# Moving VectorE's last output of an image, and its completion, ahead of two products of the next image

## The chip, the cores and the metric

One core of a Trainium2 chip runs the program. The metric is the device time of one execution in microseconds (us), as the median of several runs; lower is better. The program works on 32 images one after the other in four stages. The change touches the second stage, which samples each image at shifted positions.

## The reference, cut to what matters

The input is 32 images of 56x56 pixels and 64 channels in fp32. Four blocks follow each other, each added to its own input: window attention, a deformable sampling, a branch convolution and a vector quantisation. The sampling block, on the group-normalised image, is:

```
offsets = conv3x3(x, kernel) + bias          # two shifts for every channel and pixel
coords  = clip(offsets + grid, 0, size - 1)
lt, rb  = floor(coords), ceil(coords)
frac    = coords - lt
vals_t  = vals_lt + (vals_rt - vals_lt) * frac[..., 0]
vals_b  = vals_lb + (vals_rb - vals_lb) * frac[..., 0]
mapped  = vals_t + (vals_b - vals_t) * frac[..., 1]
x = x + mapped
```

## The kernel before

The function `deform` is the sampling stage. An image lies over 128 partitions: 64 channels times an upper and a lower half of 28 rows. Each half is cut into four chunks (c = 0 to 3) of seven rows, 392 pixels. Shifts of up to two pixels, which is what the data mostly holds, are computed without a gather: the sample is a sum over differences of neighbouring pixels, weighted by tent functions of the shift. An image whose shifts reach farther is computed again by `clip_all` and `sample_far`, behind a branch in `complete`.

Each engine has its own program, and semaphores order them; each engine works its own list strictly in the order written. For a chunk the work is:

- ScalarE (`shares`, L936) makes the tent weights `wt`; `middle` (L930) copies one row sum out of PSUM; `offsets` (L914) takes the convolution's result for the next image out of PSUM into `u`, and `sample_input` (L903) and `conv_input` (L892) scale the images to come.
- GpSimd (`differences`, L992) makes `dy`, `dx` and `dxy`, whose larger part falls at the start of an image.
- VectorE makes five products of differences and weights (`products`, L1090, j = 0 to 4, called P0 to P4 below), and weighs four row sums (`weigh`, L1098, W0 to W3). W2 and W3 of a chunk are done during the next chunk, behind its P0 and P1. `output` (L1110) adds the image to the finished sample, in two halves, and takes its statistics; it also is done a chunk later. `complete` (L1174), once an image, reads two flags into registers, branches over the far code, and gathers the statistics (L1183), which raises the semaphore `s_x2`.
- TensorE sums the products into five rows (`row_sum`, L814, R0 to R4, lines 810 and 811), sums the weighted rows of the chunk before (`finish`, L824, called behind R1), and convolves for the images ahead (`convolve`, L784, line 781).

The waits that matter around chunk 0 of image m are these. R3 waits for W0 and R4 for W1 (L863). `finish` waits for W3 of the chunk before and raises `s_fin`, for which `output` waits. Behind R4 of chunk 0 TensorE convolves for the second chunk of image m + 1 (L875); this waits for `offsets(m + 1, ..., 0)` of ScalarE, since both use the same PSUM banks, and that waits for `s_x2` of image m - 1 (L917), because it overwrites `u` of that image. The sync queue also waits for `s_x2`, stores the image, and loads `raw` for the next one (L751 to L757).

The 32 images run as a first pair, a loop of 14 pairs and a last pair. So each engine branches back once in two images, ahead of an even image. "Odd" and "even" below are the image in whose chunk 0 the completion of the one before is done.

Of the kernel before, what the change touches and what calls it, by code (L numbers as in the profile page):

```python
# [582 lines left out]
def deform(nc, A, S):  # L583
# [13 lines left out]
    with ExitStack() as ctx:  # L597
# [50 lines left out]
        def slot(bank):  # L648

            return ps[:, bank:bank + 2, 0:HC]  # L650

        def columns(t):

            return t.rearrange("p (y s x) -> p s y x", s=2, x=XW)

        def sums(t):
            return t.rearrange("p s (y x) -> p s y x", x=XW)
# [32 lines left out]
        def wait(eng, s, value):  # L690

            if type(value) is not int or value > 0:
                eng.wait_ge(s, value)
# [324 lines left out]
        def _(dve):  # L1018
# [27 lines left out]
            def clip(m, p):  # L1046

                uy, ux = u[:, p, 0, :].rearrange("p (y s x) -> p y s x", s=2, x=XW), shifts(p)[1]
                dve.wait_ge(s_off, 8 * (m + 1))
                dve.tensor_tensor(uy[:, 0:R], uy[:, 0:R], row_lo[:, :, 0:R].rearrange("p s y -> p y s").unsqueeze(3).to_broadcast([P, R, 2, XW]), ALU.max)  # L1050
                dve.tensor_tensor(uy[:, HR - R:HR], uy[:, HR - R:HR], row_hi[:, :, HR - R:HR].rearrange("p s y -> p y s").unsqueeze(3).to_broadcast([P, R, 2, XW]), ALU.min)
                dve.tensor_tensor(ux[:, :, 0:R], ux[:, :, 0:R], col_lo[:, 0:R].unsqueeze(1).to_broadcast([P, HR, R]), ALU.max)
                dve.tensor_tensor(ux[:, :, W - R:W], ux[:, :, W - R:W], col_hi[:, W - R:W].unsqueeze(1).to_broadcast([P, HR, R]), ALU.min)
                dve.drain().then_inc(s_u, 1)

            def clip_all(p):

                uy, ux = shifts(p)
                right = u[:, p, 0, :].rearrange("p (y s x) -> p s y x", s=2, x=XW)[:, 1]
                held = spare[:, 0:2].rearrange("p k (y x) -> p (k y) x", x=XW)  # L1060
                for h in range(2):
                    dve.tensor_copy(held[C * h:C * h + C], right[C - C * h:P - C * h])
                dve.drain()
                dve.tensor_copy(right, held)
                dve.drain()
                for op, ry, cx in ((ALU.max, row_lo, col_lo), (ALU.min, row_hi, col_hi)):
                    dve.tensor_tensor(uy, uy, ry[:, 0, :].unsqueeze(2).to_broadcast([P, HR, W]), op)
                    dve.tensor_tensor(ux, ux, cx[:].unsqueeze(1).to_broadcast([P, HR, W]), op)
                    dve.drain()

            def farthest(m, p):

                dve.tensor_reduce(far[:], u[:, p, :, :].rearrange("p k j -> p (k j)"), AX.X, ALU.max,
                                  apply_absolute_value=True)
                dve.drain()
                dve.tensor_scalar(fard[:], ident[:], far[:, 0:1], None, ALU.mult).then_inc(s_far, 1)

            def reaches(m, p):
                dve.wait_ge(s_all, m + 1)
                dve.tensor_reduce(farm[:], ps[:, 6:8, LC:LC + C], AX.XY, ALU.max).then_inc(s_read, 1)  # L1080
                dve.drain()
                dve.tensor_scalar(reach[:, p], farm[:], 1.0, float(W), ALU.add, ALU.min)
                dve.tensor_scalar(over[:], farm[:], float(R), None, ALU.is_gt)
                dve.drain()
                dve.tensor_copy(reachf[:, p], reach[:, p])
                dve.tensor_copy(isfar[:, p], over[:])
                dve.drain()
                dve.tensor_copy(reach[:, p], reachf[:, p])

            def products(m, p, c, j):  # L1090
                N = CH * m + c
                wait(dve, s_sum, 5 * N + j - 3)
                x = dxy[:, RC * c + j - 1:RC * c + j - 1 + RC, :] if j else dx[:, RC * c:RC * c + RC, :]
                taps = bass.AP(tensor=x.tensor, offset=x.offset, ap=[x.ap[0], [1, T], [WD, RC], [1, W]])
                dve.tensor_tensor(terms[:, (5 * c + j) % 4].rearrange("p t (y x) -> p t y x", x=W), taps,  # L1095
                                  wt[:, c % 2, 1].rearrange("p t (y x) -> p t y x", x=W), ALU.mult).then_inc(s_prod, 1)

            def weigh(N4, c, j):  # L1098

                N = N4 + c  # L1100
                dve.wait_ge(s_sum, 5 * N + j + 2)
                if j == 0:
                    wait(dve, s_fin, N - 1)
                dve.tensor_tensor(columns(rows[:, c % 2, j, :]), sums(slot(2 + 2 * ((5 * c + j + 1) % 2))), columns(wt[:, c % 2, 0, j, :]),  # L1104
                                  ALU.mult).then_inc(s_row, 1)

            def image(c):
                return raw[:].rearrange("c (y x) -> c y x", x=FR)[:, MG + RC * c:MG + RC * (c + 1), 0:W]

            def output(m, p, c, stored):  # L1110
                out = x2o[:, LC * c:LC * (c + 1)]
                if c == 0:
                    dve.wait_ge(s_raw, 48 * (m + 1))
                    if stored is not None:
                        dve.wait_ge(*stored)
                dve.wait_ge(s_fin, CH * m + c + 1)
                for s in range(2):
                    dve.scalar_tensor_tensor(out=columns(out)[:, s], in0=image(c)[:, :, XW * s:XW * s + XW], scalar=res[:, p, 0:1],
                                             in1=sums(slot(6))[:, s], op0=ALU.mult, op1=ALU.add).then_inc(s_out, 1)
                dve.drain()  # L1120
                dve.bn_stats(st6[:, c, :], out)
# [52 lines left out]
            def complete(m, p):  # L1174
                n = dve.value_load(reach[0:1, p, 0:1], min_val=0, max_val=W)
                is_far = dve.value_load(isfar[0:1, p, 0:1], min_val=0, max_val=1)
                with dve.If(is_far > 0):
                    dve.drain()
                    clip_all(p)
                    for c in range(CH):  # L1180
                        sample_far(p, c, n)
                dve.drain()
                dve.bn_aggr(mv2[:, p, :], st6[:].rearrange("p a b -> p (a b)")).then_inc(s_x2, 1)  # L1183
# [3 lines left out]
            def stored(i, p, first):  # L1187

                if first and p == 0:
                    return None  # L1190
                return (s_st[1 - p], 48 * (i + p))

            def body(i, first, last):
                for p in range(2):
                    m = 2 * i + p
                    start = first and p == 0
                    for c in range(CH):
                        before, N4 = (c - 1, CH * m) if c else (3, CH * m - CH)
                        if c < 2:
                            dve.wait_ge(s_pl, 2 * m + c + 1)  # L1200
                        dve.wait_ge(s_wt, CH * m + c + 1)
                        products(m, p, c, 0)
                        if not (start and c == 0):
                            weigh(N4, before, 2)
                        products(m, p, c, 1)
                        if not (start and c == 0):
                            weigh(N4, before, 3)
                        if c == 2:
                            reaches(m, p)
                        products(m, p, c, 2)  # L1210
                        if c == 1:
                            farthest(m, p)
                        if c == CH - 1 and not (last and p == 1):
                            clip(m + 1, 1 - p)
                        products(m, p, c, 3)
                        weigh(CH * m, c, 0)
                        products(m, p, c, 4)
                        weigh(CH * m, c, 1)
                        if c > 0:
                            output(m, p, c - 1, stored(i, p, first))  # L1220
                        elif not start:
                            output(m - 1, 1 - p, 3, None)
                            complete(m - 1, 1 - p)

            pairs(dve, body)
            weigh(CH * (B - 1), 3, 2)
            weigh(CH * (B - 1), 3, 3)
# [946 lines left out]
```

## Time and profile before

| | us |
|---|---|
| median of 3 runs | 6892.59 |
| their lowest and highest | 6881.88, 6893.65 |
| the profiled execution, its own time | 6905.38 |
| its span in the trace | 6903.6 |
| sampling stage, about | 2235 to 4675 of the span |
| TensorE busy, VectorE busy, over the span | 5670.0, 5010.6 |

The profiled execution is another one than the three runs: its own time is 12.8 us above their median. In the trace a start is counted from the begin of the span. An idle time in brackets stands ahead of the instruction, with what ended it. "issue" is time in which the engine waited for nothing that the profile shows.

### The profile page before, as it was taken

The page shows a single profiled execution, that of the slowest core. Times are in us where ns is not written, and L with a number is a line of the kernel's source. Part 1 is how long each engine was busy: PE and PEld are TensorE (multiplying, and loading weights), DVE is VectorE, ACT ScalarE, POOL GpSimd, SP SyncE. Part 2 cuts the span into 40 slices and gives each one's busy share as a digit, 9 for nine tenths or more (in the row PEclk, how much of TensorE's full clock was granted, in tenths as well). Part 3 has the DMA queues.
Part 4 walks back from the last instruction along what each step waited for, and adds up shares of the span by engine and source line. Part 5 has one row for each costly group of instructions (what it writes and reads, how often), then busy time and mean ns, then how long its engine had stood idle before and what let it go on. Part 6 is the DMA issues. An engine that isn't in the chain of part 4 may idle for free. (4 is left out here: it accounts for less than half of the span.)

```text
span 6903.6 us, 240594 instructions
## 1 busy us (share of the span) xinstructions
PE 5670.0 (82%) x103779; PEld 3877.9 (56%) x103779; DVE 5010.6 (73%) x8502; ACT 3546.3 (51%) x5176; POOL 2702.1 (39%) x1572
## 2 busy tenths in 40 slices
PE   6888888888886888888888888887899968676666
PEld 4666666666664666666666666663555546333332
DVE  7888888888884777777777777788222245888887
ACT  5777777777775556655555566553323223111111
POOL 5766766676773111211121112110000000677777
PEclk9999999999998999999999999998999989666666
DMA  1101011011102232233223322327455455454544
GB/s 34 32 22 32 23 32 32 22 32 28 25 23 46 49 63 51 51 67 60 51 51 65 61 51 51 65 42 166 96 112 111 107 159 203 108 134 124 136 124 97
DMA packets 380025, 490.28 MB, mean 71 GB/s; under 512 B 295648, under 2 KB 331744, under 8 KB 360544
## 3 DMA queue, kind: packets, MB, share of 16 engines
q1 hardware_dynamic: 353376, 449.37, 28.0%
q0 software_dynamic: 25600, 25.74, 1.7%
q8 instruction: 803, 13.16, 0.8%
q14 instruction: 246, 2.02, 0.1%
HBM read 342.80 MB, written 132.11 MB: 69 GB/s over the span
## 5 line engine op out<-in xcount | busy, mean ns | idle before, releaser
L1890 POOL DMA_INDIRECT qu_code<-in_emb_t,qu_index x800 | 754.2, 943 | 1524.8 <-DVE qu_index L2016 1340.1
L781 PE MATMUL df_ps<-df_xc,df_wc 64*64 64x392 f32 x9216 | 915.7, 525 | 228.4 <-ACT df_u L928 145.8
L1095 DVE TENSOR_TENSOR df_terms<-df_dxy,df_wt 128x1568 f32<-128x1568 f32 x512 | 1059.0, 2078 | 3.6
L455 POOL TENSOR_TENSOR at_shifted<-at_score,at_smax 128x1568 f32<-128x1568 f32 x256 | 722.1, 2821 | 627.9 <-DVE at_smax L533 625.0
L1001 POOL TENSOR_TENSOR df_dy<-df_xd 128x600 f32<-128x600 f32 x64 | 177.3, 2770 | 1983.8 <-PE df_ps L811 1944.0
L300 PE MATMUL at_psR<-at_ident,at_prob 128*128 128x128 f32 x4096 | 583.2, 291 | 251.4 <-POOL at_prob L460 144.1
L781 PEld LDWEIGHTS df_ps<-df_xc,df_wc 64*64 64x64 f32 x9216 | 422.3, 142 | 629.0 <-issue 491.3
L460 POOL TENSOR_TENSOR at_prob<-at_prob,at_rsum 128x1568 f32<-128x1568 f32 x256 | 732.7, 2862 | 1.1 <-DVE at_rsum L541 1.1
L300 PEld LDWEIGHTS at_psR<-at_ident,at_prob 128*128 128x128 f32 x4096 | 473.2, 148 | 323.7 <-ACT at_on L397 125.1
L912 ACT ACTIVATE df_u<-df_ps,df_bc 64x84 f32<-64x84 f32 (+3 forms) x768 | 259.2, 337 | 759.4 <-PE df_ps L781 598.6
L810 PE MATMUL df_ps<-df_terms,df_minus 64*64 64x196 f32 x5120 | 582.8, 332 | 80.4 <-DVE df_rows L1104 49.9
L1407 PE MATMUL br_ps<-br_a,br_w 32*32 32x392 f32 x18432 | 552.4, 510 | 44.2 <-issue 40.9
L810 PE MATMUL df_ps<-df_terms,df_ident 64*64 64x196 f32 x5120 | 578.5, 330 | 0.0
L811 PE MATMUL df_ps<-df_terms,df_minus 64*64 64x196 f32 x5120 | 577.7, 333 | 0.0
L811 PE MATMUL df_ps<-df_terms,df_ident 64*64 64x196 f32 x5120 | 569.1, 330 | 0.0
L529 DVE TENSOR_TENSOR at_score<-at_psS,at_table 128x784 f32<-128x784 f32 x512 | 471.4, 960 | 119.7 <-PE at_psS L286 113.2
L385 ACT ACTIVATE at_prob<-at_shifted 128x1568 f32<-128x1568 f32 x256 | 397.8, 1554 | 281.1 <-POOL at_shifted L455 281.0
L1104 DVE TENSOR_TENSOR df_rows<-df_ps,df_wt 128x392 f32<-128x392 f32 x512 | 286.0, 559 | 330.0 <-PE df_ps L811 325.6
L1797 PE MATMUL qu_ps<-qu_ecode,qu_xa 64*128 64x256 f32 x1536 | 387.7, 610 | 161.9 <-DVE qu_index L2016 160.2
L391 ACT ACTIVATE at_pT<-at_psR 128x392 f32<-128x392 f32 x1024 | 444.7, 501 | 121.8 <-PE at_psR L300 117.6
L810 PEld LDWEIGHTS df_ps<-df_terms,df_minus 64*64 64x64 f32 x5120 | 395.9, 134 | 159.9 <-issue 146.9
L1407 PEld LDWEIGHTS br_ps<-br_a,br_w 32*32 32x32 f32 x18432 | 329.0, 104 | 260.3 <-issue 128.3
(259 smaller groups left out, 13064.3 us busy)
## 6 DMA issues: line engine op xcount, KB each, us to landing
qu_z<-z SPq DMA_DIRECT2D x64, 1568.0 KB, 6.6
df_ahead<-x SPq DMA_DIRECT2D x64, 826.0 KB, 16.2
df_raw<-x SPq DMA_DIRECT2D x64, 826.0 KB, 11.3
br_x<-x SPq DMA_DIRECT2D x128, 392.0 KB, 5.5
z<-br_z SPq DMA_DIRECT2D x256, 196.0 KB
x<-at_frame SPq DMA_DIRECT2D x16, 1740.5 KB
at_xtok<-in_x SPq DMA_DIRECT2D x32, 784.0 KB, 8.4
x<-df_x2o SPq DMA_DIRECT2D x64, 392.0 KB, 4.0
```

The lines of the kernel that those rows point to most:

```text
L300: mm = pe.transpose(bank(v, use)[:, 128 * r:128 * r + 128], prob[:, a % 4, k:k + 2, :], ident[:])
L385: act.activation(prob[:, n % 4, :, 0:TOK], shifted[:], ACT.Exp).then_inc(s_exp, 1)
L391: act.activation(pT[:, w], bank(v, use).rearrange("p (r e n) -> p r e n", r=4, e=2)[:, :, :, 0:TOK], ACT.Copy).then_inc(s_act, 1)
L455: nc.gpsimd.tensor_tensor(shifted[:], score[:, n % 2], smax[:, n % 2].unsqueeze(2).to_broadcast([P, 32, TOK]), ALU.subtract).then_inc(s_su ...
L460: nc.gpsimd.tensor_tensor(pr, pr, rsum[:, (n - 1) % 2].unsqueeze(2).to_broadcast([P, 32, TOK]), ALU.mult).then_inc(s_prob, 1)
L529: dve.tensor_tensor(score[:, n % 2].rearrange("p (g b x) m -> p b g (x m)", g=2, b=2)[:, k], psS[:, 2 * k:2 * k + 2, 0:HEADS * TOK], table ...
L781: mm = pe.matmul(ps[out, k, 0:LC], wc[half, 3 * row + x, out], xc[half, y:y + RC, x:x + W], start=start, stop=stop)
L810: pe.matmul(ps[half, bank, 0:HC], sign[half, half], left[half], start=start, stop=stop)
L811: mm = pe.matmul(ps[other, bank + 1, 0:HC], sign[half, half], right[half], start=start, stop=stop)
L1095: dve.tensor_tensor(terms[:, (5 * c + j) % 4].rearrange("p t (y x) -> p t y x", x=W), taps, wt[:, c % 2, 1].rearrange("p t (y x) -> p t y ...
L1407: mm = pe.matmul(ps[32 * c:32 * c + 32, 4 + j, 0:LB], w2[32 * j:32 * j + 32, tap, :], a1[32 * j:32 * j + 32, p, HR * h + RB * c + y:HR * h ...
L1890: pool.indirect_dma_start(out=code[0:rows, p, n, :], out_offset=None, in_=A["emb_t"], in_offset=bass.IndirectOffsetOnAxis(ap=index[0:rows, ...
```

## The change

In chunk 0 of every image but the first, `output` of the last chunk of the image before, and `complete` of that image, stood behind P4 and W1. They now stand behind P2, ahead of P3. All instructions stay as they are, and so do the other engines' lists.

```diff
@@ -1208,6 +1208,9 @@
                         if c == 2:
                             reaches(m, p)
                         products(m, p, c, 2)
+                        if c == 0 and not start:
+                            output(m - 1, 1 - p, 3, None)
+                            complete(m - 1, 1 - p)
                         if c == 1:
                             farthest(m, p)
                         if c == CH - 1 and not (last and p == 1):
@@ -1218,9 +1221,6 @@
                         weigh(CH * m, c, 1)
                         if c > 0:
                             output(m, p, c - 1, stored(i, p, first))
-                        elif not start:
-                            output(m - 1, 1 - p, 3, None)
-                            complete(m - 1, 1 - p)
```

## Rows read from the trace of the kernel before

**Rows 1.** Windows, the sampling stage: start:end, length, busy (instructions) by engine, PEclk, DMA share, GB/s

```profile
2320.00:4600.00 2280.00, 2013.21 (x36209) 1517.50 (x36213) 1721.72 (x1814) 1355.64 (x2027) 436.25 (x177) 0.96 0.30 57
```

**Rows 2.** Waits, same stretch: who waited for whom, us in total, times, longest

```profile
ACT df_u L912 <- DVE df_mv L1183: 154.2, 30, 7.4
...
PE df_ps L781 <- ACT df_u L928: 139.7, 28, 6.7
```

**Rows 3.** Timeline of VectorE, chunk 0 of an odd image: start, length, instruction [idle]

```profile
2924.08 0.55 DVE L1104 TENSOR_TENSOR df_rows<-df_ps,df_wt 128x392 f32<-128x392 f32 x1
...
2927.84 3.84 DVE L1095 TENSOR_TENSOR df_terms<-df_dxy,df_wt 128x1568 f32<-128x1568 f32 x1
...
2932.08 1.77 DVE L1095 TENSOR_TENSOR df_terms<-df_dxy,df_wt 128x1568 f32<-128x1568 f32 x1
2933.78 0.55 DVE L1104 TENSOR_TENSOR df_rows<-df_ps,df_wt 128x392 f32<-128x392 f32 x1
2934.25 0.73 DVE L1118 SCALAR_TENSOR_TENSOR df_x2o<-df_raw,df_res,df_ps 128x196 f32<-128x196 f32 x2
...
2937.02 0.26 DVE L1183 BATCH_NORM_AGGREGATE df_mv<-df_st 128x2 f32<-128x24 f32 x1 [1.38 <-issue]
2937.32 1.79 DVE L1095 TENSOR_TENSOR df_terms<-df_dx,df_wt 128x1568 f32<-128x1568 f32 x1
```

**Rows 4.** Timeline of TensorE, the same chunk

```profile
2917.78 4.16 PE L781 MATMUL df_ps<-df_xc,df_wc 64*64 64x392 f32 x48
...
2928.63 0.33 PE L811 MATMUL df_ps<-df_rows,df_ident 64*64 64x196 f32 x1
...
2930.29 0.33 PE L811 MATMUL df_ps<-df_dy,df_ident 64*64 64x196 f32 x1
...
2934.57 0.35 PE L810 MATMUL df_ps<-df_terms,df_minus 64*64 64x196 f32 x1 [0.28 <-DVE df_rows L1104]
...
2936.14 0.33 PE L811 MATMUL df_ps<-df_dy,df_ident 64*64 64x196 f32 x1
...
2940.37 5.87 PE L781 MATMUL df_ps<-df_xc,df_wc 64*64 64x392 f32 x48 [3.91 <-ACT df_u L928]
```

**Rows 5.** Timeline of ScalarE and of GpSimd, the same chunk

```profile
2931.12 1.51 ACT L950 ACTIVATE df_wt<-df_wt 128x1568 f32<-128x1568 f32 x1
2937.38 1.03 ACT L912 ACTIVATE df_u<-df_ps,df_bc 128x112 f32<-128x112 f32 x3 [4.75 <-DVE df_mv L1183]
...
2926.41 3.62 POOL L1004 TENSOR_TENSOR df_dxy<-df_dy 128x1239 f32<-128x1239 f32 x1
```

**Rows 6.** Timeline of VectorE, chunk 0 of the even image that follows

```profile
3001.54 3.36 DVE L1095 TENSOR_TENSOR df_terms<-df_dxy,df_wt 128x1568 f32<-128x1568 f32 x1
...
3009.18 0.73 DVE L1118 SCALAR_TENSOR_TENSOR df_x2o<-df_raw,df_res,df_ps 128x196 f32<-128x196 f32 x2
...
3014.15 0.26 DVE L1183 BATCH_NORM_AGGREGATE df_mv<-df_st 128x2 f32<-128x24 f32 x1 [3.58 <-issue]
```

**Rows 7.** Timeline of TensorE, the same even image

```profile
3005.38 0.33 PE L811 MATMUL df_ps<-df_rows,df_ident 64*64 64x196 f32 x1
...
3017.61 6.66 PE L781 MATMUL df_ps<-df_xc,df_wc 64*64 64x392 f32 x48 [6.21 <-ACT df_u L928]
```

**Rows 8.** Timeline of TensorE, a later even image: last matmul of the finish, and convolution

```profile
4389.76 0.33 PE L811 MATMUL df_ps<-df_rows,df_ident 64*64 64x196 f32 x1
...
4400.72 6.31 PE L781 MATMUL df_ps<-df_xc,df_wc 64*64 64x392 f32 x48 [5.64 <-ACT df_u L928]
```

**Rows 9.** Timeline of VectorE, W0 of chunk 1: the odd image, then the even

```profile
2951.69 0.57 DVE L1104 TENSOR_TENSOR df_rows<-df_ps,df_wt 128x392 f32<-128x392 f32 x1 [2.42 <-PE df_ps L811]
...
3029.72 0.57 DVE L1104 TENSOR_TENSOR df_rows<-df_ps,df_wt 128x392 f32<-128x392 f32 x1 [3.73 <-PE df_ps L811]
```

**Rows 10.** DMA queues, 3011.35 to 3014.04: queue, kind, packets, MB, share

```profile
q14 instruction: 1, 0.01, 1.1%
```

**Rows 11.** Windows, the begin of the even image's convolution; columns as in rows 1

```profile
3016.00:3022.00 6.00, 4.39 (x28) 1.97 (x32) 6.00 (x6) 5.09 (x9) 0.00 (x0) 0.50 1.17 172
```

## The prediction, made before the changed kernel was built or run

> **What bounds the kernel now.** I read the page first, for the stage that the change touches, then the busy times of that stage, its list of waits, and last the timelines of two neighbouring images, engine by engine. In 2280 us of the stage TensorE is busy for 2013 and VectorE for 1722 [rows 1]: neither is full, so what counts is which wait ends last. The list of waits shows a chain once per image: ScalarE's offsets wait for VectorE's completion, 154.2 us in 30 times, and TensorE's convolution then waits for those offsets, 139.7 us in 28 times, some 5 us each [rows 2]. In the timeline of an odd image the reader is to see TensorE done with R4 at 2936.14 + 0.33 = 2936.47 and idle for 3.91 until the convolution at 2940.37; ScalarE was free at 2932.63 and waited for the statistics that started at 2937.02 [rows 3 to 5]. An even image idles for 6.21 [rows 7], because 3.58 lie ahead of its statistics where the odd one has 1.38 [rows 3, 6].
>
> The idle time has a second price. 48 matmuls of the convolution take 4.16 us where they follow work directly, but 5.87 and 6.66 us behind those two waits [rows 4, 7]. In 3016 to 3022 the granted clock is 0.50, the lower level of 1.2 GHz [rows 11]. So a wait costs 1.71 us more in the odd image and 2.50 more in the even one.
>
> After the convolution TensorE sets the pace: W0 of chunk 1 waits for it for 2.42 and 3.73 us [rows 9]. These are VectorE's reserves, and an earlier end of the convolution is worth its full length up to there. I find TensorE and VectorE tightly coupled from there to the image's end, so I take the shift as kept.
>
> **The change part by part.** Nothing is added or removed. The output and the completion overtake P3, W0, P4 and W1. Behind them in VectorE's list wait just these four, and TensorE waits for W0 with R3 and for W1 with R4. So the wait does not vanish: TensorE's idle time moves from behind R4 to ahead of R3. What counts is whether the convolution starts earlier.
>
> New order, odd image. P2 ends at about 2927.9, the finish at 2928.63 + 0.33 = 2928.96 [rows 3, 4]: the output can start at 2929.00, after a new wait of 1.1 us. From the output's start to the statistics is 2937.02 - 2934.25 = 2.77, and 0.30 more to the next product [rows 3]: statistics at 2931.77, P3 at 2932.07. P3 took 3.84 before, under GpSimd's last operation, which ends at 2926.41 + 3.62 = 2930.03 [rows 3, 5]; it now lies behind that and takes 1.77 as P4 did. From a product's start to the next instruction is 1.70, from a weighing's start to the next 0.47 [rows 3]. W0 thus runs from 2933.77 to 2934.32, P4 starts at 2934.24, W1 runs from 2935.94 to 2936.49. TensorE starts a row sum 0.24 behind a weighing's end (2933.78 + 0.55 = 2934.33 against 2934.57), and one takes 1.90 [rows 3, 4]: R3 from 2934.56 to 2936.46, R4 from 2936.73 to 2938.63. The offsets, 2.99 from their start to the convolution [rows 4, 5], start behind ScalarE's work at 2932.63 and are long done. The convolution starts at 2938.65, 1.72 earlier than at 2940.37.
>
> The clock: R2 ended at 2930.62 [rows 4], so TensorE idles for 3.94, as long as before, and I charge the same 1.71 us, now to R3 and R4. Of it 0.27 is absorbed, since R4 would have waited so long for W1. Gain 1.72 + 0.27 = 2.0 us.
>
> Even image. P2 ends at 3004.90 and the finish at 3005.38 + 0.33 = 3005.71 [rows 6, 7]. The output starts at 3005.75. Its way to the statistics is 3014.15 - 3009.18 = 4.97 [rows 6]: 3010.72. With the same steps W0 ends at 3013.27, W1 at 3015.44, R4 at 3017.58, and the convolution starts at 3017.60, against 3017.61. The start gains nothing, because the 4.97 now stand ahead of W0. TensorE's idle time is 6.1 us as before and costs the same 2.50, of which 0.27 is absorbed: gain 0.3.
>
> A lagging even image. In short: the new order puts the convolution 9.69 us (odd) and 11.89 us (even) behind the end of the finish; the old one had 11.41 and 11.90. In six of the 15 even images (near 2688, 2842, 3148, 3916, 4070 and 4377 us) the finish comes late, and only 10.63 lie between (4390.09 to 4400.72) [rows 8]. These lose 1.26 - 0.27 = 1.0 us.
>
> The sum: 15 odd images with a convolution ahead at 2.0 are 30.0; nine even at 0.3 are 2.7; six lagging at -1.0 are -6.0. Together 27 us. The first pair and the last image are outside the loop and I count them like the rest, or at nothing. Against the profiled execution's own 6905.4 us this gives 6878; that execution lies 12.8 above the median of the runs, so the forecast for the median is 6892.6 - 27 = 6866.
>
> Costs that no row shows. The odd image's output now overlaps GpSimd's operation for 1.03 us. Bounds: nothing, or all of it (15 us in all). I take nothing, since a weighing at 2924.08, under GpSimd, takes 0.55 as at 2933.78 [rows 3], and like the output it reads one operand from PSUM. The Trainium skill (SBUF — State Buffer, the part on the two separate sides) says that a VectorE instruction with two SBUF inputs contends with GpSimd and one with at most one doesn't; by that the cost would be nothing as well, and the trace agrees with 3.84 against 1.77 for the products. The sync queue's store and loads start 3 to 5 us earlier with the completion; no transfer is on the path, so nothing.
>
> **The rivals.** First, the clock stays up, since the row sums now cut the idle time differently. Against it: the idle times stay 3.9 and 6.1. Then the odd image would gain 1.72 + 1.71 = 3.43, held at 3.3 by VectorE's reserve (2.42 plus the 0.9 by which its chunk 1 starts earlier), an ordinary even one 2.5, a lagging one 0.9: 49 + 23 + 5 = 77 us, 6815.
>
> Second, the branch. The 3.58 of the even image hold a transfer of code: one packet of the instruction queue falls between its branch and its landing [rows 10]. Odd images do without, by the difference of 2.2. The change moves the branch four VectorE instructions forward in the code, and so may change which of the two pays. If the odd ones pay, their gain is -0.2 and the total -6: 6899, no change. If the even ones stop paying, they gain 2.2 more: 60 us, 6833. I take neither, as four instructions are few beside the code that is jumped over. The Trainium skill (Runtime: NRT & Kernel Launch, Instruction fetch mechanics) says that a taken branch to a target outside the two code pages held forces a fetch of its page before execution goes on; by that, either is possible.
>
> Third, on the other side, the finish. VectorE's list now stands still until TensorE has finished the last chunk; every microsecond by which the finish comes later holds up W0, and through it R3, by one. For it speak the lagging images; against it, that odd images show the same distance each time. If a stretch at the lower clock fell ahead of the finish in every image, at 2.1 us (the mean of 1.71 and 2.50), the total would be 27 - 30 x 2.1 = -36: 6929. It decides from 0.9 us per image on, and is slower by over 0.2% from 1.4 on.
>
> Fourth, the shift is not kept: behind chunk 1 a wait not seen here takes it back. Then about 6888.
>
> **How the numbers follow.** The measurement can tell about 0.2%, 14 us, from no change; the three runs spread over 12 us. The forecast gets 0.56, with its own range of 14 to 45 us gained, 6848 to 6879; the bounds of the output's cost lie in it. The clock and the cheaper even branch, faster too, get 0.18. The dearer odd branch 0.10 and the lost shift 0.08, both within 0.2%. The late finish 0.08, slower. So faster 0.74, same 0.18, slower 0.08. The range of 8 in 10 leaves out the late finish and the outer half of the two ends: 6822 to 6890.
>
> **What would show it.** Right: the statistics start about 5 us earlier against the chunk's begin in odd images, 3.4 in even ones; R3 is preceded by an idle time of some 4 and 6 us, ended by W0; the convolution's wait for the offsets is gone from the list, and its 48 matmuls take near 4.2 us; P3 takes 1.8 in odd images; an odd image shortens by about 2 us, an even one hardly. Wrong: if the convolution stays long, the clock was charged twice; if the odd image's idle time ahead of the statistics is near 3.6, the branch decided; if the output waits for the finish for over 2 us, the third rival holds.

## The result, and the profile after

The changed kernel takes 6864.87 us, the median of five runs (6856.35 to 6869.31), against 6891.79 for the kernel before (five runs, 6878.98 to 6893.65). The ratio is 0.9964 with an interval of 0.995 to 0.9979: faster by 26.9 us. The forecast was 6866.

The two profiled spans differ by more, 6903.6 and 6854.5. From the first product of the sampling stage to its last output the profiled executions need 2437.8 and 2414.4 us, 23.4 less; the rest lies in stages that the change does not touch. Ahead of the sampling stage they take 2234.9 in the kernel before and 2230.4 after, behind it 2230.9 and 2209.8. I take that for spread between executions: the profiled executions of the kernels below had 2215.4 to 2240.7 behind it.

First the sampling stage of the kernel after, the window that answers to [rows 1] (start:end, length, busy by engine in the order PE, PEld, DVE, ACT, POOL, PEclk, DMA share, GB/s):

```profile
2320.00:4600.00 2280.00, 2025.83 (x36455) 1539.41 (x36451) 1701.82 (x1827) 1359.26 (x2024) 448.57 (x180) 0.95 0.29 57
```

Little is to be seen in it. The list of waits says more (who waited for whom, us in total, times, longest); it answers to [rows 2]:

```profile
PE df_ps L810 <- DVE df_rows L1104: 154.8, 33, 6.3
DVE df_mv L1183 <- issue: 75.2, 30, 3.8
...
DVE df_x2o L1118 <- PE df_ps L811: 35.3, 30, 3.0
...
ACT df_u L912 <- DVE df_mv L1183: 30.1, 15, 3.1
```

ScalarE's 154.2 us of waiting for the completion have become 30.1, and the convolution's wait for the offsets, 139.7 us, is gone from the list. In its place TensorE waits 154.8 us for weighed rows, with R3; before, that was 34.2. The output's new wait for the finish is 35.3 in 30 times, 1.2 each. So far this is what the prediction drew: one wait under another name.

Now the timelines. VectorE in chunk 0 of an odd image that begins at 2908.14, and of the even one that follows and begins at 2982.77 (start, length, instruction, idle time before it); they answer to [rows 3] and [rows 6]:

```profile
2919.17 0.75 DVE L1118 SCALAR_TENSOR_TENSOR df_x2o<-df_raw,df_res,df_ps 128x196 f32<-128x196 f32 x2 [1.11 <-PE df_ps L811]
...
2921.96 0.26 DVE L1183 BATCH_NORM_AGGREGATE df_mv<-df_st 128x2 f32<-128x24 f32 x1 [1.38 <-issue]
2922.14 1.73 DVE L1095 TENSOR_TENSOR df_terms<-df_dxy,df_wt 128x1568 f32<-128x1568 f32 x1
2923.78 0.55 DVE L1104 TENSOR_TENSOR df_rows<-df_ps,df_wt 128x392 f32<-128x392 f32 x1
...
2994.14 0.75 DVE L1118 SCALAR_TENSOR_TENSOR df_x2o<-df_raw,df_res,df_ps 128x196 f32<-128x196 f32 x2 [1.10 <-PE df_ps L811]
2999.14 0.26 DVE L1183 BATCH_NORM_AGGREGATE df_mv<-df_st 128x2 f32<-128x24 f32 x1 [3.59 <-issue]
```

TensorE in the same two chunks and, for the even image, on to chunk 2; they answer to [rows 4] and [rows 7]:

```profile
2918.76 0.33 PE L811 MATMUL df_ps<-df_rows,df_ident 64*64 64x196 f32 x1
...
2924.57 0.56 PE L810 MATMUL df_ps<-df_terms,df_minus 64*64 64x196 f32 x1 [3.81 <-DVE df_rows L1104]
...
2929.44 4.14 PE L781 MATMUL df_ps<-df_xc,df_wc 64*64 64x392 f32 x48
...
3001.76 0.55 PE L810 MATMUL df_ps<-df_terms,df_minus 64*64 64x196 f32 x1 [6.01 <-DVE df_rows L1104]
...
3007.27 4.14 PE L781 MATMUL df_ps<-df_xc,df_wc 64*64 64x392 f32 x48
...
3016.91 0.38 PE L810 MATMUL df_ps<-df_terms,df_ident 64*64 64x196 f32 x1 [0.80 <-issue]
...
3020.95 2.80 PE L781 MATMUL df_ps<-df_xc,df_wc 64*64 64x392 f32 x28
3025.95 2.88 PE L781 MATMUL df_ps<-df_xc,df_wc 64*64 64x392 f32 x18 [2.20 <-issue]
```

In both images the idle time stands ahead of R3, as long as it was (3.81 and 6.01), the row sums behind it are long instead of the convolution, and the convolution's 48 matmuls take 4.14 against 5.87 and 6.66. In the odd image it ends 25.44 us behind the chunk's begin (2929.44 + 4.14 - 2908.14), where it was 28.2; in the even one 28.64, where it was 29.71. The last two rows are new and were not in the prediction. The convolution of chunk 1 breaks off behind 28 matmuls; the engine waits 2.20 us for nothing but its own instructions, and the 18 matmuls behind that take as long as the 28 ahead. The window behind the break (columns as above) shows why:

```profile
3026.70:3030.00 3.30, 3.30 (x34) 1.90 (x30) 0.00 (x0) 0.00 (x0) 0.00 (x0) 0.50 0.02 5
```

The granted clock is at 1.2 GHz, TensorE's lower level. Such a stretch of 3.41 us lies in chunk 2 of nine of the 15 even images; before, in none. Over chunk 2 of an even image TensorE now waits 1.64 us for its own instructions, where it waited 0.67, and spends 2.05 us at the lower clock on average, where it spent none.

The chunks (distances between their first products, mean over the 14 odd and 15 even images of the loop and behind it, us) then give the account:

```
             chunk 0  chunk 1  chunk 2  chunk 3   image
odd  before    19.32    21.08    21.03    15.19   76.62
odd  after     18.29    19.73    21.49    15.15   74.66
even before    20.45    21.86    20.93    13.46   76.71
even after     21.07    19.87    23.08    13.46   77.48
```

To the end of chunk 1 the odd image gains 2.38 and the even one 1.37. In chunks 2 and 3 the odd one gives 0.42 back, and the even one 2.15, more than it had. Fourteen odd images make -27.4 us and 15 even ones +11.6; the rest of the 23.4, 7.6 us, lies in the first pair and the end. The even image's loss of 2.15 is nearly accounted for: 0.97 us of longer waits, and some 1.0 for 2.05 us at half the clock, which is an estimate, as all the work in them is taken to take twice its time.

### The profile page after: what moved, and what is told of

It reads as the page before. It is cut to its first block and busy times, and to the rows that moved or that the text cites. A ratio compares the mean times of both kernels' runs of the same rounds, so it can differ in the third digit from the quotient of the medians.

```text
span 6854.5 us, 240594 instructions
## 1 busy us (share of the span) xinstructions
PE 5640.0 (82%) x103779; PEld 3879.1 (57%) x103779; DVE 4973.8 (73%) x8502; ACT 3545.9 (52%) x5176; POOL 2704.7 (39%) x1572
## 5 line engine op out<-in xcount | busy, mean ns | idle before, releaser
L1095 DVE TENSOR_TENSOR df_terms<-df_dxy,df_wt 128x1568 f32<-128x1568 f32 x512 | 1025.4, 2008 | 3.6
L781 PE MATMUL df_ps<-df_xc,df_wc 64*64 64x392 f32 x9216 | 865.8, 499 | 83.0 <-issue 55.3
L810 PE MATMUL df_ps<-df_terms,df_minus 64*64 64x196 f32 x5120 | 618.3, 345 | 189.6 <-DVE df_rows L1104 164.2
L781 PEld LDWEIGHTS df_ps<-df_xc,df_wc 64*64 64x64 f32 x9216 | 398.8, 134 | 445.9 <-issue 322.9
L810 PE MATMUL df_ps<-df_terms,df_ident 64*64 64x196 f32 x5120 | 606.4, 340 | 7.7 <-issue 7.7
L811 PE MATMUL df_ps<-df_terms,df_minus 64*64 64x196 f32 x5120 | 610.7, 346 | 0.0
L811 PE MATMUL df_ps<-df_terms,df_ident 64*64 64x196 f32 x5120 | 595.3, 340 | 1.2 <-issue 1.2
L810 PEld LDWEIGHTS df_ps<-df_terms,df_minus 64*64 64x64 f32 x5120 | 418.8, 141 | 272.0 <-issue 251.1
L533 DVE TENSOR_REDUCE at_smax<-at_score 128x32 f32<-128x1568 f32 x256 | 457.3, 1786 | 23.8 <-issue 0.5
```

Of the source, the lines that this page charges most:

```text
L533: dve.tensor_reduce(smax[:, n % 2], score[:, n % 2], AX.X, ALU.max).then_inc(s_max, 1)
L781: mm = pe.matmul(ps[out, k, 0:LC], wc[half, 3 * row + x, out], xc[half, y:y + RC, x:x + W], start=start, stop=stop)
L810: pe.matmul(ps[half, bank, 0:HC], sign[half, half], left[half], start=start, stop=stop)
L811: mm = pe.matmul(ps[other, bank + 1, 0:HC], sign[half, half], right[half], start=start, stop=stop)
```

## The experiments

Theory: the change pays in odd images alone; in the even ones, where the long way to the statistics now stands ahead of W0, the shift is given back and more. What it and its rival make of each run is quoted there. The first four kernels place the output and the completion differently; `p == 1` is an odd image.

**e1: the change in odd images alone.**

```
-                        if c == 0 and not start:
+                        if c == 0 and p == 1:
                             output(m - 1, 1 - p, 3, None)
                             complete(m - 1, 1 - p)
...
+                        elif p == 0 and not start:
+                            output(m - 1, 1 - p, 3, None)
+                            complete(m - 1, 1 - p)
```

> The new order in odd images alone; even images keep the old one. Theory (the gain is an earlier start of the convolution, 2 us in odd images, while even images lose 0.8 each): the stage shortens by about 27 us, and what the even images lost in the changed kernel, 12 us, is not lost: 30 to 40 us faster than before in all, ratio near 0.995, 4 to 12 us faster than the changed kernel. Rival (odd and even images are coupled, and what odd images gain is partly taken back in the even ones whatever their order): even images lengthen by 0.5 us or more although their order is the old one, and the total stays at or under the changed kernel's 27 us.

6872.2 us against 6912.12 on the same chip, 0.995 [0.9931, 0.9968]; the stage in the profile takes 2402.0. An odd image takes 75.24 and an even one 76.06. Half of the change gives as much as the whole (0.9964 [0.995, 0.9979]), as the theory has it. The images are coupled, though: of the gain, 0.65 us fall on each even image, whose order is the old one, and an odd image gains 1.38 where it gained 1.96 in the changed kernel.

**e2: the change in even images alone** (the same edit with p exchanged).

> The new order in even images alone. Theory: odd images stay at 76.6 us; even images gain about 1.4 us up to the end of chunk 1 and lose about 2.1 in chunk 2, so the total is 5 to 15 us slower than before, ratio 1.001 to 1.002. The prediction's own sum for even images says 3 us slower. Rival (the loss in chunk 2 comes from the odd image's earlier end ahead of it): even images gain 1 to 1.5 us, total 15 to 22 us faster.

6937.36, 1.0039 [1.0024, 1.0054]: slower by some 25 us. The stage takes 2470.2, even images 78.18, and the unchanged odd ones 77.38, where they had 76.62. The two halves of the change thus have opposite signs. They do not quite add up: 0.995 times 1.0039 is 0.9989, where the whole change has 0.9964. The loss is larger than I had expected, and a part of it falls on the image that was not changed.

**e4: odd images as changed, even ones behind W0.**

```
                         weigh(CH * m, c, 0)
+                        if c == 0 and p == 0 and not start:
+                            output(m - 1, 1 - p, 3, None)
+                            complete(m - 1, 1 - p)
                         products(m, p, c, 4)
```

> Odd images as in the changed kernel; in even images output and completion stand behind W0, so that R3 need not wait for them. Theory: the even image's convolution starts about 0.9 us earlier than in both kernels, idle time ahead of R4 about 5.6 us, none ahead of R3: even images 0.5 to 1 us shorter than before, total 35 to 45 us faster than before. Rival (in even images whatever is gained up to chunk 1 comes back as TensorE's waits for issue and its low clock in chunk 2): even images at or above their old 76.7 us, total no better than with odd images alone.

6867.56, 0.9939 [0.9923, 0.9954]. The profiled stage takes 2409.3, no less than e1's 2402.0, and an even image 76.24, where e1 has 76.06, so the place behind W0 is no better for even images than the old one within what one trace can tell.

**e3: the output early, the completion in its old place.**

```
                             output(m - 1, 1 - p, 3, None)
-                            complete(m - 1, 1 - p)
...
+                        elif not start:
+                            complete(m - 1, 1 - p)
```

> The output behind P2, the completion still behind W1, in all images. Theory (the release of the offsets by the completion makes the gain): odd images have their statistics at about 18.2 us behind the chunk's begin, against 19.0 before and 13.8 in the changed kernel, and gain 0.9 to 2.5 us; even ones have them 1 us later than before, since the output now waits for the finish and the branch still stands ahead, and lose about 1 us: total between 15 us slower and 22 us faster, less than the changed kernel. Rival (what pays is that P3 of odd images no longer runs under GpSimd's operation, 3.84 to 1.73 us): the gain of the changed kernel is kept whole, 27 us or more.

6779.83, 0.9809 [0.9791, 0.9827]: faster by 132 us. My theory had at most 22; the rival's "27 us or more" holds the number, but its cause is too small for it: P3 of odd images, 3.84 before and 1.77 here, gives 31 us at most in 15 images. VectorE in an even image of e3 shows how:

```profile
2974.05 0.74 DVE L1118 SCALAR_TENSOR_TENSOR df_x2o<-df_raw,df_res,df_ps 128x196 f32<-128x196 f32 x2 [0.87 <-PE df_ps L811]
2974.89 0.57 DVE L1121 BATCH_NORM_STATS2 df_st<-df_x2o 128x6 f32<-128x392 f32 x1
2975.37 1.77 DVE L1095 TENSOR_TENSOR df_terms<-df_dxy,df_wt 128x1568 f32<-128x1568 f32 x1
2977.06 0.56 DVE L1104 TENSOR_TENSOR df_rows<-df_ps,df_wt 128x392 f32<-128x392 f32 x1
2977.54 1.78 DVE L1095 TENSOR_TENSOR df_terms<-df_dxy,df_wt 128x1568 f32<-128x1568 f32 x1
2979.24 0.56 DVE L1104 TENSOR_TENSOR df_rows<-df_ps,df_wt 128x392 f32<-128x392 f32 x1
2979.89 0.27 DVE L1183 BATCH_NORM_AGGREGATE df_mv<-df_st 128x2 f32<-128x24 f32 x1
```

No idle time is left ahead of the statistics: they start 0.09 us behind W1, where they had 3.58 [rows 6]. The reading of the two flags, the branch and the fetch of its target's code are the sequencer's work. Directly behind `output` nothing but one statistics instruction is queued, since `output` drains VectorE ahead of it (in the even image before, the drain ends at 3009.96, with the two additions just done), and nearly all of it shows. In e3 the first flag is read at 2975.73, the branch runs at 2976.99 and lands at 2979.78, while P3, W0, P4 and W1 are still being worked on; one packet of VectorE's code is moved in between, at 2977.99. In the other images the idle time ahead of the statistics is 0.09 (odd) and 0.09 to 0.32 (even). In the waits of the stage both are down, R3's and that ahead of the statistics:

```profile
PE df_ps L810 <- DVE df_rows L1104: 75.7, 42, 2.7
...
DVE df_mv L1183 <- issue: 2.1, 8, 0.5
```

Before, idle time of that kind ahead of L1183 was 78.4 us in 30 times, and after the change 75.2. The changed order had carried the exposed branch along to its new place, ahead of R3.

New theory: the exposed branch costs its whole idle time, and what matters is the work that stands between the drain and the branch. Four kernels test it.

**e5: the output in its old place, the completion later, behind P0 of chunk 1.**

```
+                        if c == 1 and not (first and p == 0):
+                            complete(m - 1, 1 - p)
                         products(m, p, c, 1)
...
+                        elif not start:
+                            output(m - 1, 1 - p, 3, None)
```

> The output at its old place behind W1 of chunk 0, the completion two instructions later, behind P0 and W2 of chunk 1. Theory (the completion's flag reads, branch and code fetch are worked off by VectorE's sequencer alone, so they cost nothing while the engine has instructions in its queue; directly behind the output's drain it has none): the idle time ahead of the statistics falls from 1.38 and 3.58 us to under 1, chunk 1 of VectorE begins 1.4 us earlier in odd and 3.6 us earlier in even images, statistics at 19.4 us behind the chunk's begin in odd images (19.0 before) and about 18 in even ones (19.6 before): even images 1.5 to 3 us shorter, odd ones the same within 0.5; total 20 to 45 us faster than before. Rival (what pays in the third run is the output's own early place): the idle time stays and the total is within 10 us of before or slower.

6957.13, 1.007 [1.0053, 1.0086]: slower. The theory missed, and what the rival had as its sign came about (the idle time stays, the kernel is no faster); e6 tells the two apart. The idle time did not vanish, for only P0 and W2, 2.2 us, stand behind the drain there; first an odd image, then an even one:

```profile
2952.27 0.26 DVE L1183 BATCH_NORM_AGGREGATE df_mv<-df_st 128x2 f32<-128x24 f32 x1 [2.08 <-issue]
...
3030.83 0.26 DVE L1183 BATCH_NORM_AGGREGATE df_mv<-df_st 128x2 f32<-128x24 f32 x1 [1.84 <-issue]
```

The odd image now pays a fetch too: its branch runs at 2949.14 and lands at 2952.14. The statistics come at 21.9 us of the odd image, where they came at 19.0, and the convolution waits 185.3 us for the offsets instead of 139.7.

**e6: the old order, without the branch.** The flag reads, the branch and the far code behind it are left out, so images with far shifts are not computed again; e8 and e9 leave out the same.

```
-                n = dve.value_load(reach[0:1, p, 0:1], min_val=0, max_val=W)
-                is_far = dve.value_load(isfar[0:1, p, 0:1], min_val=0, max_val=1)
-                with dve.If(is_far > 0):
...
                 dve.drain()
                 dve.bn_aggr(mv2[:, p, :], st6[:].rearrange("p a b -> p (a b)")).then_inc(s_x2, 1)
```

> Old order, without the two flag reads, the branch and the code for far shifts behind it (left out; the rest is the same). Theory: the idle time ahead of the statistics is about 0.1 us in all images, statistics 1.3 us earlier in odd images and 3.5 us in even ones, and with them the convolution; with the time at the low clock that the shorter waits save, 60 to 110 us faster than before. Rival (the branch is not the price, the place of the output is): under 30 us faster.

6792.44, 0.9831 [0.9815, 0.9848]: 115 us, more than the 78.4 of idle time and more than I had expected. So the place of the output is not what pays: here it is the old one, and P3 takes 3.83 as before. But the edit takes away more than this branch. VectorE's loop also branches back ahead of each even image, and there the kernel before has a stall of its own (first its sum, then one of them):

```profile
DVE df_terms L1095 <- issue: 35.2, 13, 2.9
```

```profile
2994.56 2.83 DVE L1095 TENSOR_TENSOR df_terms<-df_dx,df_wt 128x1568 f32<-128x1568 f32 x1 [2.62 <-issue]
```

The loop's branch runs at 2991.46 and lands at 2994.25, with a code packet at 2992.46. From 2320 to 4400 us VectorE's instruction queue moves 96 packets in the kernel before and 4 in e6: without the far code next to nothing is fetched in the loop, and this stall is gone too. Chunk 3 of odd images, at whose end it lies, falls from 15.19 to 13.47, 24 us in 14 images. The rest beyond the idle times is of the size of what the lower clock took in the waits that hung on them [rows 4, 7], but it was not measured by itself.

**e8: e3's order without the branch.**

> The third run's order, without flag reads, branch and far code (left out; the rest is the same). Theory: nothing of the branch was left on the path there, so this is within 10 us of the third run, ratio 0.979 to 0.982. Rival (the branch still costs in part, through its code fetch or the sequencer's time): 20 us or more faster than the third run.

6772.64, 0.9805 [0.9788, 0.9821]; e3 has 0.9809. With the branch under four instructions, taking it out gains nothing more. In odd images chunks 0 to 2 are the same within 0.21 us each. The loop's stall is gone here as well, and that gains nothing either: chunk 3 of odd images is 1.74 shorter than in e3 and chunk 0 of even ones 1.82 longer, as the output then waits for TensorE's finish (71.1 us in the stage, 36.6 in e3). That e3 hides the completion's branch is shown by its own trace, with 2.1 us of such idle time left; e8 agrees.

**e7: e3 with the completion a little earlier**, behind W0 in odd images and behind P4 in even ones.

```
                         weigh(CH * m, c, 0)
+                        if c == 0 and p == 1:
+                            complete(m - 1, 1 - p)
                         products(m, p, c, 4)
+                        if c == 0 and p == 0 and not start:
+                            complete(m - 1, 1 - p)
                         weigh(CH * m, c, 1)
```

> Output behind P2 as in the third run; completion behind W0 in odd images and behind P4 in even ones, instead of behind W1. Theory: in odd images the branch has then 2.3 us of VectorE's work to hide under, which covers 1.4, in even images 4 us, which covers 3.6: statistics earlier by 2.2 and 0.5 us than in the third run, no idle time ahead of them over 0.5, output's wait for the image data (47.8 us in 29 times in the third run) nearly gone: 0 to 25 us faster than the third run, ratio 0.977 to 0.981. Rival (what is left of the completion's time no longer matters, as the convolution now waits for R4): same as the third run within 10 us.

6774.07, 0.9797 [0.9781, 0.9814], the fastest kernel that computes everything, though not to be told from e3. It beats both kernels of this study by 2.0% and some 1.7%. The statistics came earlier by 2.17 and 0.54 us, as expected. In odd images, where the completion now stands early, chunk 2 takes 22.45 (20.92 in e3); in even ones 20.69.

**e9: the changed order without the branch.** This asks whether the branch alone explains why e3 beats the changed kernel.

> The changed kernel's order, without the two flag reads, the branch and the far code (left out; the rest is the same). Theory (what parts the changed kernel from the third run is the exposed branch alone): odd images gain 1.3 us and even ones 3.5 us more at their statistics, W0 and R3 than the changed kernel, and the total comes to that of the third and eighth run, ratio 0.978 to 0.984, 110 to 150 us faster than before. Rival (the output and completion ahead of P3 cost TensorE an idle time whatever the branch): at least 30 us slower than the eighth run, ratio 0.985 or more.

6840.8, 0.9896 [0.9876, 0.9916]. It doesn't: without any branch the changed order is still 62 us longer in the stage than e8 (2371.3 against 2309.6). Its chunks 0 and 1 are short, as they should be, but chunk 2 takes 22.67 in odd and 24.13 in even images, where e8 has 20.82 and 20.80. It is also 58 us longer than e6, the old order without the branch (2313.6): with the branch out of both, the change under study is a loss (0.9896 against 0.9831, intervals apart). First e8's waits, then e9's:

```profile
PE df_ps L781 <- issue: 44.1, 30, 2.2
PE df_ps L810 <- issue: 29.1, 14, 3.2
```

```profile
PE df_ps L781 <- issue: 60.4, 28, 3.3
PE df_ps L810 <- issue: 57.2, 40, 4.5
```

Over the stage TensorE waits 44.4 us more for its own instructions; in chunk 2 it is 0.31 us more in odd and 1.65 more in even images. At the lower clock it spends 0.98 us (odd) and 2.73 us (even) of chunk 2, against nothing and 0.23 in e8. This is the give-back of the changed kernel in a purer form. The next three kernels ask what such a wait is.

**e10: the changed kernel with TensorE's code moved.** 128 waits that are long satisfied stand ahead of TensorE's loop; nothing else changes. They move the code by 64 instructions and not by 128, as the expectation has it: the trace has 63 instructions at their line, two waits in all but the first.

```
+            for k in range(128):
+                pe.wait_ge(s_w, 16 * 15)
             pairs(pe, body)
```

> The changed kernel with 128 waits that are already satisfied put into TensorE's list ahead of its loop, which moves the loop's code by 128 instructions; the rest is the same. Theory (TensorE's waits for issue of some 2 us around chunk 1 and 2 are fetches of its code, at fixed places of the code): the wait that stood inside the convolution behind R2 of chunk 1, after 28 of its 48 matmuls, stands elsewhere, some 30 to 50 matmuls away, and the waits stay some 1.5 us behind the end of a code transfer. Rival (it belongs to the work at that place): it still stands after 28 matmuls of that convolution, 1.5 to 2.5 us long.

6979.96 in its only run, against 6911.76 for the kernel before; the profiled stage takes 2525.6 against 2414.4. The waits themselves take some 7 us, once; in the 29 images from the third to the last but one the loss is 108 us. The convolution of chunk 1 of an odd image, on TensorE, first in the kernel after, then in e10:

```profile
2942.35 4.13 PE L781 MATMUL df_ps<-df_xc,df_wc 64*64 64x392 f32 x46
2948.41 0.54 PE L781 MATMUL df_ps<-df_xc,df_wc 64*64 64x392 f32 x1 [1.94 <-issue]
```

```profile
2973.18 1.52 PE L781 MATMUL df_ps<-df_xc,df_wc 64*64 64x392 f32 x14
2978.02 6.13 PE L781 MATMUL df_ps<-df_xc,df_wc 64*64 64x392 f32 x33 [3.31 <-issue]
```

The break, behind 46 matmuls in the kernel after, lies behind 14: 32 matmuls earlier. Each is a weight load and a matmul, so that is the 64 instructions. In even images it went from behind 28 matmuls to ahead of the convolution. In both kernels it stands at its place in all 13 full rounds of the loop that the trace has. The wait thus belongs to a place in the code and not to a place in the work, and each ends some 1.5 us behind the end of a transfer of the instruction queue; in the kernel after one of 16 KB, from 3023.25 to 3024.45, has the matmuls resume at 3025.95.

**e11: the old order with the same 128 waits.**

> The old order with the same 128 satisfied waits ahead of TensorE's loop as in the tenth run. Theory (where the code transfers fall in TensorE's work is a cost of its own, in either order): the wait inside the convolution behind R2 of chunk 1 moves by 32 matmuls here too, it is longer than the 1.4 us of before, and the stage is 40 to 130 us longer than with the code at its old place. Rival (only the new order suffers from it, as the old one's wait ahead of the convolution covers the transfers): the stage is within 20 us of before.

6990.85 in its only run, against 6911.46; the stage takes 2524.0, 86 more than before (83 in the same 29 images). There too the break moves to behind 14 matmuls. The place of the code costs as much in either order, so the orders can't be ranked by it alone.

**e12: e7 with 192 such waits.** 192 waits are 96 instructions by the trace. I took them for 192, and hoped to move the break 16 matmuls on, to where it is hidden.

> The seventh run's order with 192 satisfied waits ahead of TensorE's loop, which is 64 instructions, 16 matmuls, the other way round a code block of 256 than the tenth run is from none. Theory (fixed places of the code): the wait inside the convolution behind R2 of chunk 1 stands 16 matmuls later in even images, at the 44th instead of the 28th, and in odd images behind the convolution, in R3; the time differs from the seventh run by more than 10 us, more likely to the shorter, 0 to 40 us, ratio 0.974 to 0.980. Rival (the code's place matters only through a bad meeting such as the tenth run's): within 10 us of the seventh run.

6821.07, 0.9872 [0.9849, 0.9895]: 47 us slower than e7, where I had expected the same or less. The break shows up 48 matmuls earlier, which is the 96 instructions, in R2, with waits of 1.5 to 2.6 us in odd images and 2.0 to 3.4 in even ones. How far the code must be moved to gain is open.

## Why the prediction came out as it did

The total held: 26.9 us measured, 27 forecast. It held partly because errors cancelled; that it came so near is luck.

**The shift of the wait**: right. Odd statistics start 13.82 us behind the chunk's begin (13.77 worked out), even ones 16.37 in the image shown (16.16). R3 is preceded by 3.81 and 6.01 us of idle time (3.94 and 6.1), the output waits 1.1 for the finish, P3 takes 1.73 in the odd image, and the completion's way kept its 2.8 and 5.0.

**The clock's price**: right in kind, too large in size. The forecast charged R3 and R4 with 1.71 and 2.50 us. In the odd image the convolution should then have ended 26.2 us behind the begin and ended at 25.44; in the even one at 29.4 and ended at 28.64. So 0.8 us less is lost in each of these two, and the gain to that point is 2.8 and 1.1 instead of 2.0 and 0.3.

**Lagging even images**: the term of six at -1.0 was off in its count. Two of the even images after, near 2525 and 2828 us, have the finish later than 12.8 us behind the begin with P2 on time; before there were six. Why these two, no run shows.

**The step that failed** is "I find TensorE and VectorE tightly coupled from there to the image's end, so I take the shift as kept". That is the fourth rival, which had 0.08. In odd images it is nearly true (0.42 of 2.38 lost); in even ones chunk 2 takes back 2.15 of 1.37. The even images were forecast to lengthen by 3.3 us in all and lengthened by 11.6; e2, in which they stand alone, shows the loss as a time of the kernel. The forecast was saved by the first pair and the end, some 8 us together, and by odd images, whose larger gain paid for what they gave back.

What the runs show of the cause is this. The give-back is more waiting of TensorE for its own code in chunk 2, and a lower clock behind it; it is there without VectorE's branch (e9) and in the odd images of e7, and as good as absent when the completion stands behind W1 (e8) or the order is the old one (e6). What they do not isolate is why the order sets it. In an odd image of the kernel before, the next transfer of TensorE's code starts 1.7 us behind the begin of the convolution of chunk 0, after the change 6.7 (2.0 and 6.8 in the even images shown), as if the wait ahead of the convolution had let the fetch run ahead; that fits, but no run here held the transfers and moved the wait alone. The Trainium skill (Runtime: NRT & Kernel Launch, Instruction fetch mechanics) describes the crossing of a code block as one step of its queue, mostly hidden. The traces agree in the main: of some 21 transfers of TensorE's code in a pair of images, two show as a break in every round of the kernel before. But those two cost 1.1 to 2.0 us each there, up to 3.0 after the change and up to 4.8 in e10.

**The branch**: the second rival did not come about; odd images pay 1.38 and even ones 3.59, as before. But the prediction took 2.77 and 4.97 from the output to the statistics as one price, of which 1.38 and 3.58 were an exposed branch with its flag reads. It did not ask what of that the order could hide, and so has nothing of the kind of e3's 132 us. The even image's code packet lies between its branch and its landing [rows 10], and e3 shows that such a fetch costs nothing where VectorE has enough work queued. The Trainium skill (Runtime: NRT & Kernel Launch, Instruction fetch mechanics) has a taken branch stall until the code of a target outside the window has come; the trace agrees for the sequencer, with 2976.99 to 2979.78 in e3, while the engine's queued work goes on.

## What to carry to other kernels

Where a profile shows idle time ended by "issue" ahead of one instruction in every round, look at what the sequencer does there: the two register reads and the branch were free here with 2.3 us of work queued where no code was fetched (e7, odd images) and with 4.4 us where a packet was (e3); 2.2 us were too little for the latter (e5). With none they cost 1.4 and 3.6 us. Moving a wait to an earlier place gains only what the engines behind it keep, so follow the gain past the next two stages before it is counted, and give a gain that is only assumed to be kept a larger chance of being lost. This long loop on TensorE has breaks at fixed places in its code; where a profile shows such breaks, compare orders with those in view. And look at what else an edit takes away: leaving out the far code removed a second stall, at the loop's end.

## What the runs showed of the hardware

- The flag reads and the branch took 1.38 us of VectorE's time behind a drain without a code packet and 3.6 to 3.9 with one (kernel before). Behind four queued instructions of 4.4 us, 0.09 was left without a packet and 0.09 to 0.32 with one (e3).
- Moving TensorE's loop by 64 instructions (128 waits, two to an instruction) lengthened the stage by 111 us in one order and by 86 in the other, 1.2 to 1.6% of the kernel. That is more than the change under study.
- VectorE's loop fetched code all the time with the far code in it (96 packets of 8 KB in 2080 us, and 2.7 us of idle time at its branch back on average) and hardly any without it (4 packets, e6).
- A wait of some 2 us for code in the middle of a convolution was followed by 3.4 us at the lower clock in nine of 15 even images.
